# Clearing the semaphores of one attention with one range instruction on TensorE

### What is the reference?

```python
def ffn(x, ...):                       # 16 heads of 16, run twice per batch
    q, k, v = heads(Wq, bq), heads(Wk, bk), heads(Wv, bv)
    q_scaled = (q / norm(q) + query_embedding) * softplus(temperature)
    attn = softmax(einsum('bhqd,bhkd->bhqk', q_scaled, k) / sqrt(16))
    h = einsum('bhqk,bhkd->bhqd', attn, v)          # then merged to 256 channels
    out = h * gates_of(h @ Wr.T + br, h @ Ws.T + bs)
    return out @ Wp.T + bp

x = x + 0.5 * ffn(layernorm(x), ...)
x = x + recurrence_and_mlp(layernorm(x), ...)
x = x + 0.5 * ffn(layernorm(x), ...)
```

### What does the change do?

The semaphores that count within one attention are declared in a row, from `xt_ps` to `mrow_in`; four others that stood among them (`v_ones`, `attn_done`, `ms_ready`, `ms2_ready`) are declared behind them. TensorE clears the range, 64 semaphores, in one instruction in place of 64. The waits ahead of it and the increment of `attn_done` behind it stay.

```diff
-        ms_ready, ms2_ready = sem("ms_ready"), sem("ms2_ready")
...
-        v_ones, pv_done, o_copied, attn_done = (sem(n) for n in ("v_ones", "pv_done", "o_copied", "attn_done"))
+        pv_done, o_copied = sem("pv_done"), sem("o_copied")
         max_ready, max_free, m_step = sem("max_ready"), sem("max_free"), sem("m_step")
         mrow_ready, mrow_in = sem("mrow_ready"), sem("mrow_in")
+
+        per_attention = range(xt_ps.num, mrow_in.num + 1)
+        v_ones, attn_done = sem("v_ones"), sem("attn_done")
+        ms_ready, ms2_ready = sem("ms_ready"), sem("ms2_ready")
...
                 pe.wait_ge(bp_added, s + 1)
-                for done in (qk_ready, exp_done, pv_done, o_copied, max_ready, max_free, m_step, mrow_ready, mrow_in,
-                             ops_loaded, q_more_in, rest_in, xt_ps, xt_sb, q_ps, q_sq, q_ss, q_rn,
-                             q_done, qt_ps, k_ps, v_ps, v_copied):
-                    pe.sem_clear(done)
-                for x in "kq":
-                    for done in part_act[x] + part_dve[x] + left[x]:
-                        pe.sem_clear(done)
-                    for kt in range(KIN):
-                        for done in lead_stored[x][kt] + rest_stored[x][kt]:
-                            pe.sem_clear(done)
-                for done in k_in + q_in + q_late:
-                    pe.sem_clear(done)
+                pe.sem_clear(per_attention)
                 pe.sem_inc(attn_done, 1)
```

### What does the profiler show before the change?

The page is one execution under the profiler, slowest core; times in us unless marked ns, Lnnn a source line. Parts: engine busy times, 40 slices in busy tenths (PEclk is TensorE's granted clock), DMA queues, the critical chain, the costliest instruction groups (busy, mean ns, idle before and its releaser), DMA issues.

```text
span 7266.1 us, 121720 instructions
## 1 busy us (share of the span) xinstructions
PE 6828.5 (94%) x47564; PEld 2420.8 (33%) x47616; DVE 6156.9 (85%) x11796; ACT 4747.3 (65%) x5895; POOL 154.8 (2%) x57
## 2 busy tenths in 40 slices
PE   6999899999899989999989997999999999799998
PEld 3222353222422235322242224522233222462222
DVE  7999549996899954999689995599968999559996
ACT  3777536777477753677747774367764777437776
POOL 0000000000000000000000000000000000000000
PEclk9999999999999999999999998999999999899999
DMA  5000012000400001100040000110004000021100
GB/s 156 19 19 1 1 38 68 19 19 10 131 19 19 1 1 55 51 19 19 13 128 19 19 1 1 61 45 19 19 13 128 19 19 1 1 67 39 36 1 24
DMA packets 186385, 242.90 MB, mean 33 GB/s; under 512 B 15552, under 2 KB 164032, under 8 KB 185792
## 3 DMA queue, kind: packets, MB, share of 16 engines
q1 hardware_dynamic: 185792, 234.91, 11.7%
HBM read 124.75 MB, written 109.05 MB: 32 GB/s over the span
## 4 chain that ended last, share of the span: by engine, by line
DVE 73%; PE 19%; ACT 4%; issue 3%; SPq 0%; DMA 0%; DVEq 0%; another core or an unknown queue 0%; ACTq 0%
DVE pmax L928 66%; PE ps L1215 3%; PE ps L1543 3%; ACT work L633 2%; PE ps L1356 2%; PE ps L1240 2%; PE ps L1389 1%; PE ps L1255 1%; PE ps L1378 1%; PE ps L1482 1%; PE ps L1463 1%; PE ps L1297 1%; DVE st_words L1068 1%; DVE x_res L993 1%; DVE mrow L920 1%
## 5 line engine op out<-in xcount | busy, mean ns | idle before, releaser
L928 DVE TENSOR_REDUCE pmax<-ps 128x1 f32<-128x512 f32 x8192 | 5102.4, 684 | 97.1 <-PE ps L1378 53.2
L633 ACT ACTIVATE work<-ps 128x1024 f32<-128x1024 f32 x4096 | 3996.0, 1021 | 1139.7 <-PE ps L1356 1127.8
L1356 PE MATMUL ps<-work,k 64*128 64x512 bf16 (+1 forms) x16384 | 3196.7, 380 | 7.2 <-ACT work L633 1.3
L1378 PE MATMUL ps<-k,work 64*128 64x512 bf16 x8192 | 2783.5, 384 | 77.2 <-DVE pmax L928 76.2
L1389 PE MATMUL ps<-work 128*32 128x512 f32 x16384 | 2183.1, 605 | 4.8 <-ACT work L633 4.8
L1356 PEld LDWEIGHTS ps<-work,k 64*128 64x128 bf16 (+1 forms) x16384 | 964.0, 94 | 2094.7 <-ACT work L633 1585.2
L1378 PEld LDWEIGHTS ps<-k,work 64*128 64x128 bf16 x8192 | 746.9, 93 | 1304.4 <-DVE pmax L928 1030.0
L1389 PEld LDWEIGHTS ps<-work 128*32 128x32 f32 x16384 | 322.5, 108 | 510.2 <-issue 494.7
L948 DVE RECIPROCAL rden<-ps 128x16 f32<-128x16 f32 x128 | 32.5, 254 | 482.0 <-PE ps L1463 479.0
L1215 PE MATMUL ps<-work,wfc 128*128 128x512 f32 x512 | 223.2, 594 | 10.1 <-ACT work L540 10.1
L1543 PE MATMUL ps<-wmlp,work 128*128 128x256 f32 x1024 | 223.0, 379 | 0.0
(11 more groups left out here) (147 smaller groups left out, 3429.5 us busy)
## 6 DMA issues: line engine op xcount, KB each, us to landing
q_lead<-work SPq DMA_DIRECT2D x128, 256.0 KB, 2.8
k<-k_lead SPq DMA_DIRECT2D x48, 512.0 KB, 6.5
work<-q_lead SPq DMA_DIRECT2D x48, 512.0 KB, 11.6
k_lead<-work SPq DMA_DIRECT2D x64, 256.0 KB, 2.8
q_rest<-work SPq DMA_DIRECT2D x64, 256.0 KB, 2.7
k_lead<-stage_words SPq DMA_DIRECT2D x64, 256.0 KB, 3.3
k<-k_rest SPq DMA_DIRECT2D x48, 256.0 KB, 7.8
work<-q_rest SPq DMA_DIRECT2D x48, 256.0 KB, 12.7
```

The source lines that it names most:

```text
L633: act.activation(prob[:, g % 2, 2 * half:2 * half + 2, :], ps[:, E_BANK + 2 * half:E_BANK + 2 * half + 2, :], ACT.Exp)\
L928: ve.tensor_reduce(pmax[:, at:at + 1], ps[:, bank, :], AX.X, ALU.max).then_inc(max_free, 1)
L1356: return pe.matmul(ps[:, E_BANK + 2 * (h % LOW) + h // LOW, :], k6[rows, at_k:at_k + P], q6[rows, at_q:at_q + CH], start=not rest, stop=bo ...
L1378: pe.matmul(ps[:, bank, :], q6[lead_rows(h), at_q:at_q + P], k6[lead_rows(h), at_k:at_k + CH], start=True, stop=True).then_inc(max_ready, 1)
```

### What were the times without the change?

| what | us |
|---|---|
| median of three runs | 7279.22 (7269.24 to 7280.02) |
| the profiled execution | 7268.23 |
| its span | 7266.1 |
| TensorE busy | 6828.5 (94%) |
| VectorE busy | 6156.9 (85%) |
| ScalarE busy | 4747.3 (65%) |

### What was expected?

The prediction took TensorE's clears, run at eight seams while nothing else runs, to lie wholly on the path that sets the end. 8 x (7.0 clears + 1.5 clock) = 68 us; 7279 - 68 = 7211 us, range 7194 to 7234.

### Faster or slower?

Change in run time: -0.96%.

The kernel after takes 7206.38 us (median of five runs, 7201.52 to 7208.54), the kernel before 7279.22 us (five runs, 7268.99 to 7281.83): a ratio of 0.9904, with a 95% interval of 0.9889 to 0.9918. That is 72.8 us, or 9.1 us for each of the eight attentions. The profiled executions stand only 59.7 us apart (spans 7266.1 and 7206.4).

What follows compares the result with a forecast made beforehand.

Steps and rivals of the forecast that it cites:

- All of the clears lie on the path: Seam between last output copy and first transpose: its 7.6 us hold 64 clears and one increment, all setting the end.
- 63 clears at 0.117 us each, less 0.4 us for the wide one: At each of eight seams: 7.4 us removed, range clear some 0.4 us above one clear, leaving 7.0 us gained.
- 0.15 us for each semaphore of the range: Slower case at the seam: range clear takes 9.6 us, 2.1 us more per attention, about 7296 us; slower by over 0.2%: 0.03.
- The clock: Behind each seam: 3.9 us ran at granted clock 0.50; the upper level would save 1.5 us per attention.
- With an idle gap of under 2 us the clock should stay at its upper level.: TensorE at the seam: idle gap under 2 us instead of 8.3, so no fall of the granted clock expected.
- It adds and moves nothing else.: Around the seam: same waits ahead; SyncE's loads after attn_done start earlier by as much as the transposes; no size given.
- the first term: The clears removed at the seam: 7.0 us gained per attention, eight times.
- the second: The granted clock behind the seam: 1.5 us gained per attention, eight times.

### Why was the prediction right, and which of its terms was too small?

**The main cause.** 56 us of the 73 us are instructions that TensorE's sequencer no longer runs while the whole kernel waits. The seam, from the end of the last output copy to the first transpose, shrank from 7.62 to 0.61 us, eight times over. With 64 single clears put back alone, under the new numbering, the kernel took 7278.96 us, the time of before (7278.87 us beside it). With 32 clears of two it took 7241.49 us, and with the wide clear given nine times over 7254.35 us, against 7206.38 us with one. The other 16 to 17 us are TensorE's granted clock: with the 64 clears kept and matmuls set among them, so that the clock stayed at 2.4 GHz through the seam, the kernel took 7263.08 us, 15.8 us less than before. This second part holds between the medians. Of the 21 executions of the kernel before, 9 took about 7268.6 us, and against those it is only 6 us (7268.6 - 7206.4 - 56.1).

**All of the clears lie on the path.** The forecast read this from one gap: ScalarE's copy ends, nothing else is under way, and TensorE's idle time has no releaser but "issue". That held. All 7.01 us that left the gap also left the time from one seam to the next.

**63 clears at 0.117 us each, less 0.4 us for the wide one: 7.0 us per attention.** Right at 7.01 us. The 0.4 us was a guess that came close by luck: the wide clear took 0.510 us against 0.056 us for a narrow one, 0.454 us more. The way in which it could have come out slower, 0.15 us for each semaphore of the range, was wrong by a factor of about 20: 7.2 ns. The spacing of 0.117 us was the same while the granted clock stood at 1.0 and after it had fallen to 0.5 within one run of clears. The Trainium skill, on the page "TensorE: Matmul & The Clock Gate" in Part 1, says that the sequencer keeps its 1.2 GHz whatever the array's clock does. By this spacing the trace agrees.

**The clock: 1.5 us per attention, 12 us in all.** This step was mis-sized, and its place was partly wrong. Between the medians the term measured 17.2 us by the kernel with matmuls among its clears, and 16.4 us by the kernel with the single clears put back against the kernel after. The forecast counted only the 3.9 us behind the seam. Three traces, matched instruction by instruction, give for one batch (a range where the batches differ):

| stretch | single clears, execution of 7282 us | single clears, execution of 7268 us | after, execution of 7209 us |
|---|---|---|---|
| first attention, first transpose to last reciprocal | 22.2 | 21.8 | 20.2 to 21.1 |
| second attention, the same | 29.3 | 28.8 | 28.5 to 28.7 |
| last reciprocal to the next attention's first row maximum, behind the second attention | 44.0 | 43.3 | 42.6 to 43.5 |
| first 320 row maxima of the second attention | 225.8 | 224.2 | 223.7 to 224.7 |

The first column is of the kernel with the single clears put back, the second of the kernel before. Against the first, over four batches, just under 10 us of the gain come directly behind the seams, less than the 12 us forecast for that place. Some 7 us come in the score loop of the second attention, about 330 us behind the first seam, and some 3 us ahead of the score loops of the first attentions; other stretches give 2 us back. Against the second column 6 us come behind the seams and none in that score loop.

In one place of the score loop the clock stands at the lower level for 17.1 us in the execution of 7282 us, and for 6.8 us in that of 7268 us, whose clears are single too, and after (10.2 in one batch). So that part of the gain belongs to the executions of before that take some 7280 us, and not to every one. The median of before is one of these, with 12 of 21 runs, and the forecast's 12 us is the size of neither sort: it stands between the 6 us against 7268.6 and the 16 to 17 us against the median. The runs' mean granted clock points the same way: 0.977 in all 12 of these, and 0.978 or 0.979 in 8 of the 9 quicker ones. That the clock's falls shifted is shown by the traces; what makes one execution have the long fall in the score loop and another not is not settled.

The Trainium skill says on the same page, also in Part 1, that this gate knows only two levels, and that the point at which it changes is run-variable, as it isn't tied to the kernel's own start. The trace agrees on the levels, with every stretch of the clock's record at 1.0 or 0.5, and the two groups of timed runs before, 7269 and 7280 us, fit the second. The profiled execution of before was one of 7268 us, which is why the profiled pair, with 59.7 us, understated the measured difference.

**"With an idle gap of under 2 us the clock should stay at its upper level."** It did at five seams of eight. At the other three it fell behind the first transposes with a gap of 1.26 us. A short gap makes the fall rarer and shorter, 3.4 us instead of 10.2, but doesn't rule it out.

**"It adds and moves nothing else."** Nearly. At the seams of the second layer the faster transposes meet the load of the next batch's x, which starts only after `attn_done`. Timeline of VectorE in the kernel after:

```profile
1797.96 0.25 DVE L951 RECIPROCAL rden<-ps 128x16 f32<-128x16 f32 x1
1798.24 0.42 DVE L953 TENSOR_TENSOR work<-ps,rden 128x256 f32<-128x256 f32 x1
1799.53 1.41 DVE L804 BATCH_NORM_STATS2 bn<-work 128x6 f32<-128x256 f32 x4 [0.86 <-DMA work<-in_x]
```

The statistics now wait 0.86 us for that load. In the kernel before, whose transposes ran at the lower clock, they started with no wait:

```profile
1814.09 0.26 DVE L948 RECIPROCAL rden<-ps 128x16 f32<-128x16 f32 x1
1814.38 0.42 DVE L950 TENSOR_TENSOR work<-ps,rden 128x256 f32<-128x256 f32 x1
1814.73 1.39 DVE L801 BATCH_NORM_STATS2 bn<-work 128x6 f32<-128x256 f32 x4
```

So most of what the clock gives there is given back at once: against the execution of 7282 us the stretch behind the seam is only 0.6 to 0.8 us shorter in the second attention of a batch, where it is 1.1 to 2.0 us shorter in the first.

**The sum.** 68 us were forecast and 72.8 us measured: the first term was right to the microsecond, and the second was 4 to 5 us too small for the median and some 6 us too large for the quicker executions of before. That the total came as close as it did rests on the first term; that the second landed within 5 us is in part luck, as it left out the score loop and counted too much behind the seam.

### What carries over to other kernels?

Semaphore, register and clear instructions don't show as busy; look for idle time with the releaser "issue" at a seam where every engine waits, divide it by the number of such instructions, and multiply by the number of passes. Where an engine's sequencer is occupied for microseconds on the path, count TensorE's clock as a second cost. Here a part of it came 330 us later, and only in some executions. Setting matmuls into the stretch tells that cost apart from the instructions' own. When the times of the kernel before fall into groups, find out to which of them the profiled execution belongs before the two traces are subtracted.

### What was not expected of the hardware?

- A clear of a range costs little for its width: 56 ns for one semaphore, 57 ns for two, 510 ns for 64, or 7.2 ns for each further one, where a clear of its own costs 117 ns. The sequencer is held for all of it, as nine in a row took 0.574 us each.
- Eight extra fp32 matmuls (16 records in the trace) of 128x512 among 64 clears lengthened the seam by 0.17 us in all and made the kernel 15.8 us faster than the median of before.
- The same program has two times, about 7269 and 7280 us. The traces of one execution of each sort (7268 us by the kernel before, 7282 us by the one with the single clears put back) differ by 13.6 us of span and in where the granted clock falls. Neither the kernel after (7201.5 to 7208.5 us) nor the one with matmuls among its clears (7261.6 to 7265.5 us) showed such a gap in its timed runs, but the one with 32 clears of two did: 7254.5 us once, and 7240.7 to 7242.2 us three times.
